# Expert tiles of a mixture-of-experts layer: norm folded into the weights, the rows' copy moved to VectorE

## The edit

- Tile stage: the gain of the second norm is multiplied into the resident `keys` once, and its offset becomes a bias for each expert's hidden units, worked out by TensorE (64 matmuls with one column) and added with the relu. So a turned tile needs only a plain copy out of PSUM, which VectorE now does and ScalarE no longer does. The expert buffers are three instead of two. VectorE does for each tile: read the expert's number, copy the expert, copy its bias, the list of reply addresses, the tile's copy.
- SyncE reads eight slot numbers at once instead of one for each tile, and waits for one semaphore instead of three.
- Routing stage: mean and variance, and GpSimd's power, are done two chunks ahead, in two buffers; the power stands between the two sends of a chunk. The folding of the norm stands in chunks 2 to 5: 16 matmuls and three VectorE instructions each.
- Gathering stage: four rows of a token land as one contiguous run of 1024 numbers, where before each landed in a slot of its own with two numbers between.
- Context attention: SyncE issues all placing DMAs of the first two batches.

```diff
         def place(b, par):
             sp.wait_ge(self.place_ready, b + 1)
-            for half in range(1 if isinstance(b, int) and b < 2 else 2):
+            for half in range(2):
                 self.place_half(sp, half, par)
...
     def act(self, act, name, b, par, c, body):
-        if name == "rope":
-            if isinstance(b, int) and b < 2:
-                act.wait_ge(self.place_ready, b + 1)
-                self.place_half(act, 1, par)
...
+        groups = rows[:].rearrange("p (g k) d -> p g (k d)", k=K)[0:T, :, 0:K * D]
...
-        expert = [W1["aq"], W1["akc"]]
-        tileT = [W1["cq"], W1["ck"]]
+        expert = [W1["aq"], W1["akc"], sb("expert2", [P, 512])]
+        tileT = [W1[n][:].rearrange("p c n -> p (c n)")[:, 0:D] for n in ("cq", "ck")]
+        bias_of, bias = sb("bias_of", [P, E]), sb("bias", [P, 4])
...
 # SyncE
             for j in range(TILES):
                 s = j % R
-                first = sp.value_load(table[0:1, 1, j:j + 1], min_val=0, max_val=spare)
+                if s == 0:
+                    _, firsts = nc.values_load_multi_w_load_instructions(
+                        table[0:1, 1, j:j + R], engines=(mybir.EngineType.SP,), min_val=0, max_val=spare,
+                        skip_runtime_bounds_check_because="the table's entries are bounded where they are written")
                 if j >= R:
-                    sp.wait_ge(tile_turned, j - R + 1)
                     sp.wait_ge(reply_ready, j - R + 1)
-                    sp.wait_ge(reply_listed, j - R + 1)
-                sp.dma_start(rows[:, s, :], slots[bass.ds(first, P), :]).then_inc(loaded[s], 16)
+                sp.dma_start(rows[:, s, :], slots[bass.ds(firsts[s], P), :]).then_inc(loaded[s], 16)
...
-                sp.dma_start(rows[0:T, 4 * g:4 * g + 4, 0:D],
-                             replies[b * T * K:(b + 1) * T * K, :].rearrange("(t k) d -> t k d", k=K)).then_inc(gathered[g], 16)
+                sp.dma_start(groups[:, g, :],
+                             replies[b * T * K:(b + 1) * T * K, :].rearrange("(t k) d -> t (k d)", k=K)).then_inc(gathered[g], 16)
...
 # GpSimd
             power(0)
+            power(1)
             pool.wait_ge(G["emptied"], 16 * (E + 1))
             for c in range(NC):
-                if c + 1 < NC:
-                    power(c + 1)
                 send(2 * c)
+                if c + 2 < NC:
+                    power(c + 2)
                 send(2 * c + 1)
...
 # TensorE, at the end of chunk c
+                if 2 <= c < 6:
+                    if c == 2:
+                        pe.wait_ge(weights_loaded, 16 * len(larges))
+                    for e in range(EG * (c - 2), EG * (c - 1)):
+                        for f in range(DC):
+                            ins = nc.tensor.matmul(bank[7][:, e:e + 1], weights[:, e, f * P:(f + 1) * P], ln[:, 1, f:f + 1],
+                                                   start=(f == 0), stop=(f == DC - 1))
+                    ins.then_inc(folded, 1)
...
 # ScalarE
-            def tile(j):
-                act.wait_ge(tile_turned, j + 1)
-                at_least(act, hidden_full, j - 1)
-                for f in range(DC):
-                    ins = nc.scalar.activation(tileT[j % 2][:, f, 0:P], bank[4 + j % 2][:, f * P:(f + 1) * P], ACT.Identity,
-                                               bias=ln[:, 1, f:f + 1], scale=ln[:, 0, f:f + 1])
-                ins.then_inc(tile_ready, 1)
             def hide(j):
                 act.wait_ge(hidden_full, j + 1)
                 at_least(act, answered, j - 1)
-                nc.scalar.activation(hidden[j % 2], bank[6 + j % 2][:, 0:P], ACT.Relu).then_inc(hidden_ready, 1)
+                nc.scalar.activation(hidden[j % 2], bank[6 + j % 2][:, 0:P], ACT.Relu,
+                                     bias=bias[:, j % 4:j % 4 + 1]).then_inc(hidden_ready, 1)
...
 # VectorE, routing stage
             measure(0)
+            measure(1)
             scale(0)
             for c in range(NC):
-                if c + 1 < NC:
-                    measure(c + 1)
                 choose(c)
                 if c + 1 < NC:
                     scale(c + 1)
+                if c + 2 < NC:
+                    measure(c + 2)
+                if 2 <= c < 6:
+                    dve.wait_ge(folded, c - 1)
+                    these = slice(EG * (c - 2), EG * (c - 1))
+                    for f in range(DC):
+                        ins = nc.vector.tensor_scalar(weights[:, these, f * P:(f + 1) * P], weights[:, these, f * P:(f + 1) * P],
+                                                      ln[:, 0, f:f + 1], None, ALU.mult)
+                    ins.then_inc(scaled, 1)
+                    nc.vector.tensor_copy(bias_of[:, these], bank[7][:, these]).then_inc(biased, 1)
...
 # VectorE, tile stage
+            def bring(j):
+                which = dve.value_load(table[0:1, 0, j:j + 1], min_val=0, max_val=E - 1)
+                at_least(dve, answered, j - 2)
+                nc.vector.tensor_copy(expert[j % 3][:], weights[:, bass.ds(which, 1), :].rearrange("p e n -> p (e n)"))
+                nc.vector.tensor_copy(bias[:, j % 4:j % 4 + 1], bias_of[:, bass.ds(which, 1)]).then_inc(expert_ready, 1)
+                dve.wait_ge(loaded[j % R], 16 * (j // R + 1))
+                nc.vector.tensor_tensor(reply_of[:, j:j + 1], rows[:, j % R, D:D + 1], part("limit")[:, j:j + 1],
+                                        ALU.min).then_inc(reply_listed, 1)
+                dve.wait_ge(tile_turned, j + 1)
+                at_least(dve, hidden_full, j - 1)
+                nc.vector.tensor_copy(tileT[j % 2], bank[4 + j % 2][:, 0:D]).then_inc(tile_ready, 1)
+
             for j in range(TILES):
-                which = dve.value_load(table[0:1, 0, j:j + 1], min_val=0, max_val=E - 1)
-                at_least(dve, answered, j - 1)
-                nc.vector.tensor_copy(expert[j % 2][:], weights[:, bass.ds(which, 1), :].rearrange("p e n -> p (e n)")).then_inc(expert_ready, 1)
-                dve.wait_ge(loaded[j % R], 16 * (j // R + 1))
-                nc.vector.tensor_tensor(reply_of[:, j:j + 1], rows[:, j % R, D:D + 1], part("limit")[:, j:j + 1], ALU.min).then_inc(reply_listed, 1)
+                bring(j)
```

More of the change, by code:

```diff
@@ L1777, in act @@
     def act(self, act, name, b, par, c, body):
-        if name == "rope":
-            if isinstance(b, int) and b < 2:
-                act.wait_ge(self.place_ready, b + 1)
-                self.place_half(act, 1, par)
-        elif name in ("ctx0", "ctx1"):
+        if name in ("ctx0", "ctx1"):
             self.copy_out(act, c, body, self.ctxT[par][:, int(name[3]), :], lambda bank: bank[:, 0:S2])
@@ L2520, in routed_experts @@
         rows = sb("rows", [P, 8 * ROOM, D + 2])
+        groups = rows[:].rearrange("p (g k) d -> p g (k d)", k=K)[0:T, :, 0:K * D]
         xn, xT = sb("xn", [P, Q, D]), sb("xT", [P, DC, Q * T])
-        stats, mv, var, rstd = sb("stats", [P, Q, 6]), sb("mv", [P, Q, 2]), sb("var", [P, Q]), sb("rstd", [P, Q])
+        stats = sb("stats", [P, Q, 6])
+        mv, var, rstd = ([sb(f"{n}{i}", shape) for i in range(2)] for n, shape in (("mv", [P, Q, 2]), ("var", [P, Q]), ("rstd", [P, Q])))
         tops, above = sb("tops", [P, Q, 8]), sb("above", [P, Q])
@@ L2555, in routed_experts @@
         chain_sem, once = sem("chain"), sem("once")
+        folded, biased, scaled = sem("folded"), sem("biased"), sem("scaled")
+        EG = E // 4
         block = stack.enter_context(nc.Block())
@@ L2609, in power @@
                 pool.wait_ge(var_ready, c + 1)
-                nc.gpsimd.tensor_tensor(rstd[0:T, :], var[0:T, :], G["half"][0:T, 0:Q], ALU.pow).then_inc(rstd_ready, 1)
+                nc.gpsimd.tensor_tensor(rstd[c % 2][0:T, :], var[c % 2][0:T, :], G["half"][0:T, 0:Q],
+                                        ALU.pow).then_inc(rstd_ready, 1)
             def send(h):
@@ L2677, in up @@
                 for f in range(DC):
-                    ins = nc.tensor.matmul(bank[6 + j % 2][:, 0:P], expert[j % 2][:, f * P:(f + 1) * P], tileT[j % 2][:, f, 0:P],
+                    ins = nc.tensor.matmul(bank[6 + j % 2][:, 0:P], expert[j % 3][:, f * P:(f + 1) * P], tileT[j % 2][:, f * P:(f + 1) * P],
                                            start=(f == 0), stop=(f == DC - 1))
@@ L2684, in down @@
                 at_least(pe, reply_ready, j - 1)
-                nc.tensor.matmul(bank[j % 2][:, 0:D], hidden[j % 2], expert[j % 2][:, DC * P:512],
+                nc.tensor.matmul(bank[j % 2][:, 0:D], hidden[j % 2], expert[j % 3][:, DC * P:512],
                                  start=True, stop=True).then_inc(answered, 1)
@@ L2735, in reply @@
                                      scale=rows[:, j % R, D + 1:D + 2]).then_inc(reply_ready, 1)
-            tile(0)
-            tile(1)
             hide(0)
             for j in range(TILES):
-                if j + 2 < TILES:
-                    tile(j + 2)
                 if j + 1 < TILES:
@@ L2754, in _ @@
```

(28 more changed lines are left out.)

## What the kernel has to compute

```python
src = src + attn_out
x2 = _layernorm(src, ln2_g, ln2_b)
sel = jax.nn.sigmoid(x2 @ sel_w)
scores, idx = jax.lax.top_k(sel, K)                       # K = 4 of E = 32
gate = (jax.nn.one_hot(idx, E) * scores[..., None]).sum(-2)
h = jax.nn.relu(jnp.einsum('bsd,edh->bseh', x2, keys))     # keys 32 x 256 x 128
moe_out = jnp.einsum('bseh,ehd,bse->bsd', h, values, gate) # values 32 x 128 x 256
return src + moe_out
```

## The kernel as it stood

| | |
|---|---|
| median of 3 runs | 3600.51 us (3599.01 to 3603.55) |
| the profiled execution | 3620.75 us, span 3619.0 us |
| mean granted clock of TensorE | 0.931 |
| TensorE busy | 3016.1 us (83%) |
| VectorE busy | 2210.2 us (61%) |
| ScalarE busy | 1776.5 us (49%) |
| GpSimd busy | 523.5 us (14%) |
| routing stage of the experts | about 3080 to 3270 us, TensorE's granted clock 0.50 |
| tile stage | about 3275 to 3538 us, granted clock 0.92 to 1.00 |
| gathering stage | about 3540 to 3619 us |
| in the tile stage: L2630 GpSimd, scatter of the replies | 143 of 959 ns |
| in the tile stage: L2722 ScalarE, tile out of PSUM | 286 of 455 ns |
| in the tile stage: L2729 and L2734 ScalarE | 143 of 278 ns and 143 of 475 ns |
| in the tile stage: L2848 VectorE | 143 of 143 ns |

### One profiled run, no edit

The page is one execution under the profiler, slowest core; times in us unless marked ns, Lnnn a source line. Parts: engine busy times, 40 slices in busy tenths (PEclk is TensorE's granted clock), DMA queues, the critical chain, the costliest instruction groups (busy, mean ns, idle before and its releaser), DMA issues. The chain is left out here.

```text
span 3619.0 us, 79669 instructions
## 1 busy us (share of the span) xinstructions
PE 3016.1 (83%) x28616; PEld 2126.6 (59%) x28616; DVE 2210.2 (61%) x4452; ACT 1776.5 (49%) x3526; POOL 523.5 (14%) x738
## 2 busy tenths in 40 slices
PE   6997999999999969999994899899869997226771
PEld 6885555555555546667773666566647886214550
DVE  5995566666666646767773566556638886542225
ACT  3774555555555533324441444344428886226771
POOL 0000111111111100000001000000001110674550
PEclk9998999999999989999997999999979998558995
DMA  7001444444444410000002333233218776324448
GB/s 183 0 0 47 134 137 137 137 137 137 137 137 137 137 42 1 0 0 1 0 0 53 63 65 69 58 68 63 59 27 235 233 232 179 122 82 132 145 139 219
DMA packets 327190, 351.20 MB, mean 97 GB/s; under 512 B 104552, under 2 KB 304368, under 8 KB 326864
## 3 DMA queue, kind: packets, MB, share of 16 engines
q1 hardware_dynamic: 185824, 173.16, 18.5%
q10 hardware_dynamic: 128160, 141.84, 13.2%
q0 software_dynamic: 13008, 33.56, 2.8%
HBM read 109.49 MB, written 207.08 MB: 87 GB/s over the span
## 5 line engine op out<-in xcount | busy, mean ns | idle before, releaser
L1846 DVE TENSOR_REDUCE x_top<-x_scores 112x4 f32<-112x1500 f32 x128 | 219.9, 1718 | 252.8 <-PE x_scores L1696 249.5
L1059 ACT ACTIVATE x_probs<-x_held,x_minus_top 112x488 f32<-112x488 f32 x256 | 177.5, 694 | 264.1 <-DVE x_minus_top L1116 264.1
L739 POOL TENSOR_TENSOR x_rstd<-x_var,g_minus_half 112x1 f32<-112x1 f32 x128 | 78.1, 610 | 1467.0 <-DVE x_var L735 979.3
L965 PE MATMUL x_ring<-w_xkv,x_kv 128*122 128x512 f32 x512 | 233.4, 599 | 15.7 <-ACT x_k L851 15.0
L958 PE MATMUL x_ring<-x_kv,w_xkv 128*128 128x488 f32 x512 | 241.4, 595 | 0.0
L1807 ACT ACTIVATE x_probsT<-x_scores 125x1792 f32<-125x1792 f32 x96 | 159.8, 1665 | 141.7 <-PE x_scores L1715 141.7
L851 ACT ACTIVATE x_v<-x_ring 122x512 f32<-122x512 f32 (+1 forms) x224 | 109.8, 506 | 232.3 <-PE x_ring L965 181.2
L1110 DVE SCALAR_TENSOR_TENSOR x_held<-x_scores,x_keep 112x976 f32<-112x976 f32 x128 | 150.3, 1174 | 112.6 <-PE x_scores L978 105.6
L965 PEld LDWEIGHTS x_ring<-w_xkv,x_kv 128*122 128x122 f32 x512 | 92.0, 185 | 137.4 <-issue 94.2
L958 PEld LDWEIGHTS x_ring<-x_kv,w_xkv 128*128 128x128 f32 x512 | 87.8, 191 | 126.2 <-issue 126.0
L2630 POOL DMA_INDIRECT expert_replies<-m_rows,m_reply_of x143 | 137.2, 959 | 140.4 <-DVE m_reply_of L2848 103.3
(11 more groups left out here) (351 smaller groups left out, 7326.3 us busy)
## 6 DMA issues: line engine op xcount, KB each, us to landing
expert_slots<-d_empty ACTq DMA_DIRECT2D x32, 3612.0 KB, 14.4
by_position<-r_by_position SPq DMA_DIRECT2D x64, 784.0 KB, 4.4
r_bias<-by_position SPq DMA_DIRECT2D x64, 392.0 KB
m_rows<-expert_slots SPq DMA_DIRECT2D x143, 129.0 KB
x_kq_swapped<-x_kq_raw ACTq DMA_DIRECT2D x64, 243.5 KB, 3.6
x_slots<-x_kq SPq DMA_DIRECT2D x496, 30.4 KB
m_rows<-expert_replies SPq DMA_DIRECT2D x32, 448.0 KB, 10.5
w_ctx<-in_ctx SPq DMA_DIRECT2D x32, 375.0 KB
```

What stands on the lines that cost most here:

```text
L965: ins = nc.tensor.matmul(bank[0:XCK, :], self.kv[:, f, i * XCK:(i + 1) * XCK], W["xkv"][:, f, 512:1024], start=(f == 0), stop=(f == DC - 1))
L1059: nc.scalar.activation(self.probs[u % 4][0:T, :], self.held[m % 2][0:T, i, :], ACT.Exp, scale=self.scale, bias=self.minus_top[0:T, m % 2, ...
L1846: nc.vector.tensor_reduce(self.top[0:T, g, :], self.scores[0:T, :].rearrange("t (a c) -> t a c", c=512)[:, :, 0:S2], AX_X, ALU.max).then_i ...
```

## On the chip

The edit saved 2.7% of the run time.

| | before | after |
|---|---|---|
| median | 3600.15 us (4 runs, 3599.01 to 3603.55) | 3504.13 us (4 runs, 3503.64 to 3505.76) |
| the profiled execution, its span | 3620.75, 3619.0 us | 3503.64, 3501.8 us |
| TensorE, VectorE, ScalarE, GpSimd busy | 3016.1, 2210.2, 1776.5, 523.5 us | 3023.0, 2272.8, 1681.7, 526.7 us |

The ratio is 0.9733, with a 95% interval of 0.9716 to 0.9749: 96 us less. The profiled execution of the kernel before took 20 us more than its median, so a difference between the two traces overstates the change. Where it matters, a stage is compared with those.

What follows compares the result with a forecast made beforehand. The prediction took TensorE or VectorE to bound the tile stage, GpSimd's scatters the routing and full DMA engines the gathering. Savings of 54 + 14 + 14 = 82 us gave 3518 us, range 3480 to 3560.

Steps and rivals of the forecast that it cites:

- this gap and this cause: Tile stage: the 0.46 us gap is VectorE's 463 ns expert copy waiting for the down matmul; a third buffer removes it.
- 54 us forecast: Tile stage: a tile falls to 1.45 us, set by TensorE or VectorE, saving about 54 us over 143 tiles.
- Its saving of 0.38 us a tile: Tile stage: time saved on each of 143 tiles when a tile takes 1.45 us.
- the four pieces: Tile stage before: TensorE's 0.68, 0.43 and 0.22 us plus the 0.46 us gap, about 1.8 us a tile.
- its way to slower: Tile stage: reading the expert's number costs VectorE about 0.9 us, a tile takes 1.95 us, kernel 3618 us; slower 0.02.
- 0.68 + 0.43 + 0.22 = 1.33 us: Tile stage: TensorE's work for one tile, without the gap of 0.46 us that follows.
- 0.96 us: Tile stage: GpSimd's need for a tile, below the 1.35 to 1.5 us set by TensorE or VectorE.
- its fall to 0.75 us: Tile stage: ScalarE's work for a tile falls from 1.66 us to 0.75 us.
- Routing: 14 us forecast: Routing stage: power two chunks ahead frees VectorE from waiting behind sends; 14 us of GpSimd's 22.8 us waits saved.
- The folding was put at 9 us: Routing stage: folding takes about 9 us of VectorE in all, an estimate, and fits into its waits.
- Gathering: 14 us forecast: Gathering stage: runs four times as long load the full DMA engines less; 14 us saved, VectorE waiting 24.0 us before.
- Placing DMAs: nothing forecast: Context attention: moving the placing DMAs of two batches to SyncE is worth nothing visible.

## Afterwards

### Why the forecast of 3518 us came close to 3504 us, and which of its steps missed

**The main cause: a third buffer for the expert's weights.** The kernel got 96 us faster (3600.15 to 3504.13 us, ratio 0.9733). With two buffers VectorE's copy of the next expert could start only after a down matmul, and the next up matmul waited for that copy, a gap of 0.46 us in every 1.8 us. The third buffer alone, put into the kernel before, took 77 us off, and its tile stage was 192.9 us, where the kernels that had two buffers and the tile stage of before took 271 to 275 us and the full change took 195.5 us. The forecast named this gap and this cause, and that step was right. The Trainium skill states in "Perfetto Trace Analysis", section "Optimization Strategy", that the same gap repeating on the engine that should be saturated can mean too few buffers; this case's trace agrees, with gaps of 0.46 and 0.54 us in turn, and with the 77 us that a third buffer alone gave.

**The size of that gain: 54 us forecast, about 76 us found.** The forecast set a tile at 1.45 us; it is about 1.3 us (the reply scatters span 185.3 us for 142 steps). Its saving of 0.38 us a tile needs 1.83 us before, which is the mean with both gaps; the four pieces it added up give 1.79 us. Two terms were mis-sized. VectorE was feared as the next limit, with a read of the expert's number that no row priced; its way to slower priced that read at 0.9 us, and it shows as 0.20 to 0.31 us on the chain. And TensorE's work was summed as 0.68 + 0.43 + 0.22 = 1.33 us, but 0.68 us for the up matmuls held only right behind a gap. Following other matmuls they take 0.47 to 0.58 us, which makes 1.1 to 1.22 us.

**What sets the pace now: GpSimd, which the forecast had at 0.96 us.** That was only a scatter's busy time. From one to the next there are another 0.30 us, so a reply scatter goes out each 1.27 us at the best, and ScalarE waited 45.0 us for scatters to finish. TensorE's 1.1 to 1.22 us stand close behind. With every second scatter left out of the changed kernel the tile stage fell from 195.5 to 177.3 us, 1.18 us a tile, with TensorE busy for 99.11 of 100 us.

**Relieving ScalarE was counted as part of the way to the gain; it was not.** Its durations add up to 1.66 us a tile, and the forecast told its fall to 0.75 us beside the third buffer. The third buffer alone reached the same tile stage while ScalarE still had all its work, because its instructions overlap: a tile took 1.23 us of it, though with 98.96 of 100 us busy it had nothing left. The change without the folding of the norm, without the moved copy and without the eight reads at once had a ratio of 0.9732, as the full change has. In the other direction the move has a price that the third buffer hides: with two buffers in the changed kernel VectorE's longer list stands in turn with TensorE, and the kernel took 3757.88 us, 154 us more than before, some 120 us of it by TensorE's lower clock (an estimate, worked out in the last part).

**Routing: 14 us forecast, about 4 us found.** Half of the mechanism was right: VectorE no longer waits for the power behind the sends (37.1 us in the kernel with the placing alone, none after the change). The step to a gain failed. The forecast took 14 us out of 22.8 us in which GpSimd's scatters waited for VectorE, but 11.1 us of these are the wait for the stage's first rows, which the change doesn't shorten (15.6 us after it), and the two other long waits, 6.24 and 5.47 us, stand in that trace alone. Its routing stage took 182.8 us; two other kernels with the same routing code had 172.6 and 172.5 us, and waits of 13.3 us. The change has 168.9 us with waits of 15.9 us. What fell is the time of the 128 scatters, 129.1 to 125.3 us; why they ran shorter isn't shown. The profiled execution stood 20 us above its median, which was a sign to see. The folding was put at 9 us of VectorE and took 6.2 us. It did fit into waits, as forecast, within 2 us: with it the stage was 168.9 us, without it 167.2 and 167.7 us.

**Gathering: 14 us forecast, 8 us found.** The stage took 69.6 and 68.6 us with short runs and 61.3 us after the change. The mechanism was right: VectorE waited less for gathers. The size was taken from a wait of 24.0 us, but 10.8 us of that is the wait for the first gather, which longer runs don't take away (17.0 us after the change). Between the batches VectorE waited 9.7 us in the kernel with the placing alone and 1.7 us after the change, which is the gain of 8 us. The number of DMA packets fell from 327190 to 316437. The Trainium skill has in "DMA: Bandwidth & Descriptors", section "Why small descriptors are slow (HBM only)", a fixed overhead for each packet; by that rule fewer and longer runs go faster, and the trace agrees in direction, with 324 GB/s over 56 us of the stage after against 288 GB/s over 63 us with the placing alone. How much of the 8 us that overhead makes isn't shown.

**Placing DMAs: nothing forecast, 9 us found.** The forecast called this part worth nothing. Put alone into the kernel before, the placing of the first two batches by SyncE gave a ratio of 0.9974 (0.9963 to 0.9986). ScalarE had 6.42 and 6.00 us of DMA issues in its stream while the pipeline of that stage filled, and its copies out of PSUM stood behind them; no run separates this from other effects of the move. The forecast looked only at the last sixth of the program.

**The sum.** Against the trace of the kernel with the placing alone, that of the change is 76.2 us shorter in the tile stage, 8.3 us in the gathering, 3.7 us in the routing, and 1.9 us around them; with the 9 us timed for the placing that makes 99 us, where 96 us were measured. The forecast's 82 us was 22 us short in the tiles and 9 us short in the placing, and 16 us too long in the other two. So the sum came within 14 us partly by luck: errors of 31 and 16 us stood against each other.

### What to carry to other kernels

A gap that repeats once a tile and ends with a copy into a buffer is worth trying with one more buffer, alone and first, before work is moved between engines: here that gave 77 us, where the whole change gave 96 us. To find what will limit after the gap is gone, take each engine's step from start to start in a stretch where it is fed, since adding durations overstates overlapping engines (ScalarE's 1.66 us was 1.23 us) and busy time understates GpSimd's scatters (0.96 us was 1.27 us). A term of a few us is to be taken from more than one trace when the profiled execution stands above the median. And a sum of waits is to be split first: the wait for the first item of a stage (11.1 us of 22.8 in the routing, 10.8 us of 24.0 in the gathering) doesn't go away with faster items.

### What was unexpected of the hardware

A DMA issued by ScalarE costs it time in its own stream: eight small ones took 6.42 and 6.00 us, about 0.8 us each, twice in 30 us, and the kernel got 9 us faster when SyncE issued them.

TensorE's clock made a slower schedule much slower. In the changed kernel with two expert buffers, where each up matmul waited for VectorE's list, the granted clock was 1.00 from 3260 to 3290 us, with TensorE busy for 5.9 to 6.4 of each 10 us and a tile each 2.24 us. Then it fell to 0.50, which is 1.2 GHz, and stayed there to the end of the stage, with a tile each 3.17 us. The stage took 443.8 us, about 120 us of it by the clock (an estimate: 0.93 us for each of the 126 tiles or so after the fall). In the kernel before, with its shorter gap of 0.46 us, it was 0.98 to 1.00 over the middle of the stage. The Trainium skill says in "TensorE: Matmul & The Clock Gate", section "What's actually happening", that the throttled state is the default and activity releases it; by that rule matmuls can run at the lower level in a kernel whose TensorE keeps waiting, and the trace agrees, with 1.23 us for the up matmuls in it against 0.68 us in the kernel before.
